# Bond constants behind the first subtraction, urgencies for each pair of tiles, and matmuls of zeros in the head

### Which function is being tuned?

```python
disp = (x @ W_disp)...; val = (x @ W_val)...          # x: layer-normed tokens
strain = disp_win - disp[:, :, :, None, :]            # 64 window places, 16 heads, 16 values
bond_act = gelu(strain @ W_strain + rel_emb @ W_pos)
bond_logits = (bond_act @ W_bond)[..., 0]
damage_act = gelu(strain @ W_dmg + b_dmg)
damage = sigmoid((damage_act @ W_dmg_out)[..., 0] + b_dmg_out[0])
weights = softmax(where(cmask, bond_logits - 10.0 * damage, -inf))
out = (sum over the window of weights * val_win) @ W_cproj
x = x + out
# feed-forward on layernorm(x), xr and xk mixed with the token before:
x = x + sigmoid(xr @ W_r.T) * (square(relu(xk @ W_k.T)) @ W_v.T)
```

### Which lines change?

The constants `band`, `unit` and `posev` may be planned after subtraction 0, which no longer waits for `pos` and `cbd32`; the first bond matmuls and the first tanh wait for them instead, and the logits wait for `own` only in the groups that read it. TensorE multiplies `s_wb`, still all zeros, into the damage logits' bank: 28 matmuls of 512 columns at the start, then 8, 2 and 4 behind the transposes of the halo and of tiles 0 and 1. `URGENT` has eight columns in place of three, `AGE` is 5 in place of 2, `FRONT` 5 in place of 7, and most strings of `SIDE` are others. Modelled durations and times of the head are others too.

```diff
--- before.py
+++ after.py
@@ -22,6 +22,7 @@
 FIRST = [sum(TILES[:c]) for c in range(NCH)]
 GROUPS = [(c, i) for c in range(NCH) for i in range(4 * TILES[c])]
 NGR = len(GROUPS)
+OWN_DMG, OWN_BOND = 4 * TILES[0] - 1, 3 * TILES[0]
 BASE = [4 * f for f in FIRST] + [NGR]
 WIDTH = [128 * n for n in TILES]
 FED = [(2 * s, 2 * s + 1) for s in range(7)] + [(14,), (15,)]
@@ -40,7 +41,7 @@
 AHEAD = 1
 AHEAD_BOND = 1
 PAIRS = 0
-AGE = 2
+AGE = 5
 AGED = "str smax ssum snorm app appev btr bev cp x2 ln2 ln2s ytr yev"
 TUNE = ("AGE", "PAIRS")
 CHUNK = [c for c in range(NCH) for _ in range(TILES[c])]
@@ -85,12 +86,12 @@
 
 
 SIDE = {
-    "appev": "adaaadadaaaddaaad",
-    "bev": "adddddddddddadddd",
-    "lnev": "ddddddaaaaddddddd",
-    "stev": "dddddaddaadddaadd",
-    "valev": "daddddadddddadaaa",
-    "yev": "dadddddaaddddddad",
+    "appev": "ddadaaddddaadadda",
+    "bev": "ddddddadddddddddd",
+    "lnev": "addaaadadddaaddaa",
+    "stev": "ddddaaddaaaadaaaa",
+    "valev": "adddddadddddaadaa",
+    "yev": "dddaaaadadddaadaa",
 }
 
 
@@ -121,42 +122,45 @@
 
 
 URGENT = {
-    "app": (36, 18, 53),
...
-    "bev": (20, 20, 20),
...
-    "yev": (21, 20, 21),
...
+    "app": (56, 1, 5, 2, 53, 56, 56, 58),
...
+    "band": (44, 43, 44, 44, 44, 44, 43, 59),
+    "bev": (4, 12, 12, 12, 7, 39, 11, 45),
...
+    "unit": (9, 18, 43, 1, 1, 9, 15, 44),
...
+    "yev": (16, 19, 19, 19, 29, 31, 31, 34),
...
 }
-FRONT = 7
+FRONT = 5
 FEED = "mix k kev r rth kv ffn fin"
 
 
@@ -164,7 +168,7 @@
 
     name, i = key[0], key[1] if len(key) > 1 else 0
     t = FED[i][0] if name in FEED.split() else FIRST[i] if name in "disp dispev dsd dsdev stp stev sexp".split() else 0 if name == "weight" else i
-    return 0 if t < 4 else 2 if t >= 12 else 1
+    return max(t, 0) // 2
 
 
 def urgency(key, rank):
@@ -204,42 +208,42 @@
             since_chunk[key] = key[1] / 2
 
 
-    add(("cident",), "act", 0.3, (), (), (), 6.5)
-    add(("cbdsd",), "act", 0.3, (), (), (), 10.0)
+    add(("cident",), "act", 0.3, (), (), (), 7.6)
+    add(("cbdsd",), "act", 0.3, (), (), (), 8.0)
     for h in range(2):
-        add(("cwd", h), "act", 1.0, (), (), (), 12.0 + 2 * h)
-    add(("cbd32",), "act", 0.3, (("dsd0ev", 1),))
-    add(("band",), "dve", 1.8, (("cident",), ("ln", HALO)))
-    add(("unit",), "dve", 2.6, (("cident",), ("ln", 0)))
-    add(("pos",), "pe", 0.5, (("cwd", 1),), ("Q",))
-    add(("posev",), "dve", 3.0, (("pos",), ("band",), ("unit",), ("lns", TILES[0] - 1)), (), (("pos",),))
-    add(("own",), "act", 0.3, (("posev",), ("dsd0ev", 1)))
+        add(("cwd", h), "act", 1.0, (), (), (), 12.3 + 1.2 * h)
+    add(("cbd32",), "act", 0.4, (("cwd", 1),))
+    add(("band",), "dve", 1.4, (("cident",), ("sub", 0)), (), (), 0.0)
+    add(("unit",), "dve", 2.4, (("cident",), ("sub", 0)), (), (), 0.0)
+    add(("pos",), "pe", 0.7, (), ("Q",), (), 11.0, 30.0)
+    add(("posev",), "dve", 3.2, (("pos",), ("sub", 0)), (), (("pos",),), 0.0)
+    add(("own",), "act", 0.3, (("posev",),), (), (), 0.0, 5.0)
 
     for G in range(NGR):
         c, g, q = group(G)
         l = row_of(G)
-        before = () if G else (("posev",), ("cbd32",))
+        before = (("cwd", 1),) if G == 0 else (("pos",), ("cbd32",), ("cbdsd",)) if G == 1 else ()
         if G == BASE[c]:
             before += (("dsdev", c),) if c else (("dsd0ev", 0), ("dsd0ev", 1))
         add(("sub", G), "dve", 0.1 + 2.15 * columns_of(G) / 4096, before, (f"rd{G % ND}",))
         add(("gelu", G), "act", 0.05 + 3.55 * columns_of(G) / 4096, (("sub", G),), (), (), 0.0, 60.0)
-        before = (("gelu", G),) if G else (("gelu", G), ("own",))
+        before = (("gelu", G),) + ((("own",),) if G == OWN_DMG else ())
         if q == 0 and (c or l):
             before += (("tanh", c, l - 1) if l else ("tanh", c - 1, 2 * TILES[c - 1] - 1),)
         add(("lgd", G), "pe", 0.6, before, (), (f"rd{G % ND}",), 0.0, 0.0)
         if q:
-            before = (("lgd", G),) + ((("snorm", FIRST[c - 1] - 1),) if c >= 2 else ())
+            before = (("lgd", G),) + ((("posev",),) if G == 1 else ()) + ((("snorm", FIRST[c - 1] - 1),) if c >= 2 else ())
             add(("tanh", c, l), "act", 0.585, before, (), (), 0.0, 0.0)
     for G in range(NGR):
         c, g, q = group(G)
         l = row_of(G)
         for u in range(4):
-            before = (("stev", c, blocks_of(G, u)[1] // 2),)
+            before = (("stev", c, blocks_of(G, u)[1] // 2),) + ((("unit",), ("band",), ("posev",)) if G == 0 else ())
             for k in range(2):
                 add(("arg", G, u, k), "pe", 0.22, before, ("P",) if k == 0 else (), (), 0.0, 0.0)
             add(("bg", G, u), "act", 0.904 if offsets_of(G) == 16 else 0.85, (("arg", G, u, 0), ("arg", G, u, 1)), (f"rb{G % NB}",) if u == 0 else (),
                 (("arg", G, u, 0),), 0.0, 55.0)
-        before = (("bg", G, 3),) if G else (("bg", G, 3), ("own",))
+        before = (("bg", G, 3),) + ((("own",),) if G == OWN_BOND else ())
         if q == 0 and (c or l):
             before += (("comb", c, l - 1) if l else ("comb", c - 1, 2 * TILES[c - 1] - 1),)
         add(("lgb", G), "pe", 0.6, before, (), (f"rb{G % NB}",), 0.0, 0.0)
@@ -254,7 +258,7 @@
                 add(("ldx", t), "sp", 0.1, (("lns", t - 1 if t > 4 else 0),) + begun)
                 add(("ln", t), "dve", 1.8, (("ldx", t), ("lns", t - 2)), (), (), 0.0, 10.0)
             else:
-                add(("ln", t), "dve", 1.8, ((("lns", t - 2),) if t > 0 else ()) + begun, (), (), 6 + 2 * (t + 1), 10.0)
+                add(("ln", t), "dve", 1.8, ((("lns", t - 2),) if t > 0 else ()) + begun, (), (), (6.8, 8.2, 9.6, 14.5, 16.0)[t + 1], 10.0)
             add(("rs", ("ln", t)), "pool", 0.65, (("ln", t),), (), (), 0.0, 0.0)
             add(("lns", t), "dve", 0.8, (("rs", ("ln", t)),), ("T", slot_of(t)) if c else ("T",), (), 0.0, 10.0)
             add(("trl", t), "pe", 0.55, (("lns", t), ("cident",)), ("Q",), (("lns", t),), 0.0, 10.0)
@@ -284,7 +288,7 @@
             if m == 0 and c > 1:
                 begun += (("lgb", BASE[c - 1] - 1),)
             add(("stp", c, m), "pe", 0.3, begun, ("Q",), ("disp",) if m == 2 * TILES[c] - 1 else (), 0.0, 10.0)
-            add(("stev", c, m), side("stev", c), took("stev", c), (("stp", c, m),) + ((("unit",), ("posev",)) if c == 0 else ()), (), (("stp", c, m),), 0.0, 10.0)
+            add(("stev", c, m), side("stev", c), took("stev", c), (("stp", c, m),), (), (("stp", c, m),), 0.0, 10.0)
 
     for c in range(NCH):
         for ts in range(TILES[c]):
@@ -975,8 +979,8 @@
                 if G >= ND:
                     e.wait_ge(p_dmg, G - ND + 1)
                 elif G == 0:
-
                     e.wait_ge(a_wd, 2)
+                elif G == 1:
                     e.wait_ge(a_small, 2)
                     e.wait_ge(*filled_by(("pos",)))
                 if G == BASE[c]:
@@ -1215,6 +1219,8 @@
             elif nm == "gelu":
                 G = st[1]
                 e.wait_ge(v_arg, G + 1)
+                if G == 0:
+                    e.wait_ge(l_const, 5 * 16)
                 at = s_ring[:, 4096 * (G % ND):4096 * (G % ND) + columns_of(G)]
                 e.activation(out=at, in_=at, func=AF.Gelu, bias=s_bdmgc[:, 0:1]).then_inc(a_dmg, 1)
             elif nm == "bg":
@@ -1244,6 +1250,8 @@
             elif nm == "tanh":
                 _, c, l = st
                 e.wait_ge(p_dmg, BASE[c] + 2 * l + 2)
+                if c == 0 and l == 0:
+                    e.wait_ge(*emptied(("pos",)))
                 if c >= 2 and l == 0:
                     e.wait_ge(*weighed(FIRST[c - 1] - 1))
                 e.activation(out=combined(c, l), in_=logits(0).rearrange("p (s n) -> p s n", n=128), func=AF.Tanh, scale=0.5,
@@ -1302,7 +1310,14 @@
                 e.wait_ge(*emptied(HOLDER[b, n - 1]))
             return b
 
+        def keep_busy(n):
+
+            for _ in range(n):
+                e.matmul(logits(0), s_wb[:, 0:128], s_wb[:, 0:512], start=True, stop=True)
+
         loaded = set()
+        e.wait_ge(v_init, 1)
+        keep_busy(28)
         e.wait_ge(a_ident, 1)
         for st in PLAN["pe"]:
             nm = st[0]
@@ -1318,6 +1333,8 @@
                 for cb in range(8):
                     i = e.transpose(TB[b][:, cb * w:cb * w + w], s_tok[USE[("lns", t)][0]][0:w, cb * 128:cb * 128 + 128], s_ident[0:w, 0:w])
                 i.then_inc(full[b], 1)
+                if t < TILES[0]:
+                    keep_busy({HALO: 8, 0: 2}.get(t, 4))
             elif nm == "val":
                 _, t, h = st
                 src, row, pitch, off, w = normed(t)
@@ -1405,8 +1422,9 @@
                 if q == 0 and l:
                     e.wait_ge(a_tanh, l)
                 if G == 0:
+                    e.wait_ge(a_small, 2)
+                if G == OWN_DMG:
                     e.wait_ge(a_own, 1)
-                    e.wait_ge(a_small, 2)
                 e.wait_ge(a_dmg, G + 1)
```

(43 more changed lines are left out.)

### Where does the old version spend its time?

How to read it: one execution, slowest core, us unless ns; L and a number is a source line. 1 busy time by engine, 2 the same in 40 slices (tenths; PEclk the granted TensorE clock), 3 DMA queues, 4 the chain that set the end, 5 groups by cost and what they waited for, 6 DMA issues and landing times.

```text
span 712.9 us, 17074 instructions; the slowest of 8 cores (706.3 to 712.9 us)
## 1 busy us (share of the span) xinstructions
PE 591.9 (83%) x5578; PEld 320.3 (45%) x5667; DVE 526.5 (74%) x761; ACT 607.2 (85%) x537; POOL 142.5 (20%) x141
## 2 busy tenths in 40 slices
PE   1599767697899988889888988898798978998995
PEld 1344233353544455444454445454354435445553
DVE  5777456889876988788767989857966685278673
ACT  2399999999999999999889999999999988774411
POOL 2242202411061200420023110222012101310223
PEclk9989996999999999999999999999999999999999
DMA  7949984600145020731135112271007200741401
GB/s 226 144 74 192 198 142 91 177 2 31 60 126 142 16 76 1 171 112 46 46 67 164 39 59 74 58 213 43 3 1 198 85 2 1 209 110 55 104 31 60
DMA packets 58149, 65.03 MB, mean 91 GB/s; under 512 B 36419, under 2 KB 37843, under 8 KB 58068
## 3 DMA queue, kind: packets, MB, share of 16 engines
q1 hardware_dynamic: 48932, 44.45, 23.1%
q0 software_dynamic: 8208, 19.14, 13.4%
q10 hardware_dynamic: 928, 0.34, 0.2%
HBM read 56.71 MB, written 17.96 MB: 105 GB/s over the span
## 4 chain that ended last, share of the span: by engine, by line
PE 54%; issue 15%; ACT 13%; DVE 11%; DMA 3%; POOL 1%; SPq 0%; another core or an unknown queue 0%; DVEq 0%; ACTq 0%; POOLq 0%
PE ps_q L1391 11%; ACT s_bring L1229 9%; PE ps_q L1515 8%; PE ps_q L1494 6%; PE ps_q L1527 6%; PE ps_q L1330 5%; PE ps_q L1540 5%; PE ps_x L1445 4%; DVE s_ring L990 3%; ACT s_ring L1219 3%; PE ps_x L1418 2%; DMA s_xt<-xs 2%; PE ps_q L1483 1%; PE ps_q L1359 1%; DVE s_bst L920 1%
## 5 line engine op out<-in xcount | busy, mean ns | idle before, releaser
L1229 ACT ACTIVATE s_bring<-ps_q 128x1024 bf16<-128x1024 f32 (+1 forms) x256 | 249.9, 1032 | 20.3 <-PE ps_q L1391 17.5
L1219 ACT ACTIVATE s_ring<-s_ring,s_bdmgc 128x4096 bf16<-128x4096 bf16 x64 | 235.4, 3679 | 4.1 <-DVE s_ring L990 4.1
L1391 PE MATMUL ps_q<-s_band,s_S 128*128 128x512 bf16 (+1 forms) x458 | 147.3, 390 | 44.2 <-ACT s_bring L1229 28.0
L990 DVE TENSOR_TENSOR s_ring<-s_D 128x4096 bf16<-128x4096 bf16 x64 | 149.3, 2334 | 27.1 <-PE ps_x L1418 18.2
L791 POOL TENSOR_TENSOR s_rs<-s_ve,s_mhalf 128x1 f32<-128x1 f32 (+2 forms) x34 | 34.2, 1005 | 341.6 <-DVE s_ve L925 341.5
L1391 PEld LDWEIGHTS ps_q<-s_band,s_S 128*128 128x128 bf16 x512 | 45.1, 98 | 114.1 <-issue 90.8
L1515 PE MATMUL ps_q<-s_xk,s_wk 128*128 128x256 bf16 (+1 forms) x576 | 60.4, 264 | 4.0 <-DVE s_comb L1017 1.8
L1540 PE MATMUL ps_q<-s_wv,s_kact 128*128 128x512 bf16 x249 | 58.7, 378 | 5.6 <-issue 4.1
L775 POOL TENSOR_TENSOR s_x<-s_th,s_x 128x512 f32<-128x512 f32 x30 | 40.3, 1347 | 102.0 <-DVE s_th L1114 101.8
L1527 PE MATMUL ps_q<-s_wr,s_xr 128*128 128x512 bf16 x248 | 58.4, 379 | 2.4 <-DVE s_th L1114 1.3
L1494 PE MATMUL ps_q<-s_wcp,s_stageS 128*128 128x512 bf16 x249 | 58.5, 379 | 2.2 <-ACT s_stageS L1262 1.2
(11 more groups left out here) (142 smaller groups left out, 828.5 us busy)
## 6 DMA issues: line engine op xcount, KB each, us to landing
s_x<-xs SPq DMA_DIRECT2D x18, 512.0 KB, 6.4
s_v<-VALbuf SPq DMA_DIRECT2D x16, 512.0 KB, 5.5
s_e<-Ebuf SPq DMA_DIRECT2D x32, 256.0 KB, 4.8
out<-s_x POOLq DMA_DIRECT2D x15, 512.0 KB, 4.4
s_xt<-xs SPq DMA_DIRECT2D x14, 512.0 KB, 4.6
VALbuf<-s_stageS SPq DMA_DIRECT2D x16, 256.0 KB, 4.3
Ebuf<-s_w SPq DMA_DIRECT2D x16, 256.0 KB, 3.9
s_wval<-W_val POOLq DMA_DIRECT2D x8, 256.0 KB, 10.1
```

Of the source, the lines that this page charges most:

```text
L990: e.tensor_tensor(AP(s_ring[:, :].tensor, 4096 * (G % ND), [[ND * 4096, 128], [2 * w, n], [w, 2], [1, w]]), AP(d, first, [[row, 128], [ste ...
L1219: e.activation(out=at, in_=at, func=AF.Gelu, bias=s_bdmgc[:, 0:1]).then_inc(a_dmg, 1)
L1229: e.activation(out=AP(s_bring[:, :].tensor, 4096 * (G % NB) + 64 * u, [[NB * 4096, 128], [32, 2], [256, n], [1, 32]]), in_=AP(ps_q[:, :].t ...
L1391: e.matmul(BANK[b][:, 0:n], s_S[c % 2][:, 128 * slot:128 * slot + 128], s_band[:, 512 * g:512 * g + n], start=True, stop=True).then_inc(fu ...
```

### How fast was the old version?

| | |
|---|---|
| median of 3 executions | 713.69 us (713.38 to 714.72) |
| the profiled execution, its own time | 714.48 us |
| its span, slowest core (all cores 706.3 to 712.9) | 712.9 us |
| ScalarE busy | 607.2 us (85%) |
| TensorE busy | 591.9 us (83%) |
| VectorE busy | 526.5 us (74%) |
| GpSimd busy | 142.5 us (20%) |
| chain that ended last | PE 54%, issue 15%, ACT 13%, DVE 11%, DMA 3% |

### What did the forecast say?

The prediction took ScalarE to bound the kernel between 40 and about 620 us. Its terms, -4.5 for the head, +2 for copies and -2 for order at the end, summed to -4.5 us; it forecast 709.2 us, range 701 to 718.

### What happened to the run time?

The kernel needs nearly the same time, 0.41% more.

Slower: the median of seven executions is 717.93 us (717.04 to 718.52), against 715.06 us (713.38 to 717.37) for seven of the kernel before. The ratio is 1.0041, 95% interval [1.0025, 1.0057]. The forecast was 709.2 us.

The account below looks back on a forecast made before the run.

Parts of the forecast that it names:

- two microseconds back in the last 90 us: Last 90 us, where ScalarE works only 40.95 of 93 us: the new order was to change the time by -2 us.
- ScalarE 4.5 us ahead out of the head: Head: ScalarE gets work earlier and is counted 4.5 us ahead at 36.3 us, entering the sum as -4.5.
- the disp matmuls: Head: zeros ahead of the sixteen 320-column matmuls, which took 4.43 us, were to bring back about 2.0 us.
- +2 for copies: ScalarE: copies added by the side strings, 8.3 us, perhaps 6 before 620 us, count +2 us net of waits.
- two gelus cover the constants: Head: 6.4 us of constants now delay the bond side, but two gelus of 3.7 us were to cover them.
- The counter-case of the prediction: ScalarE's bound stretch: copies lie wholly there, new order fills no wait, 8.3 - 4.5, about 717.5 us; slower overall 0.28.
- The zeros and the clock: Rival: zeros make the granted clock fall earlier, already 0.70 from 30 to 40 us; no size given; slower overall 0.28.

### Why was the prediction wrong?

**Main cause.** The change loses its time in the last stretch, from the start of the last softmax exponential to the end: 57.1 us after against 54.0 us before, on each of the eight cores. All that the change does ahead of it comes out even: the exponential starts at a median of 656.3 us over the cores, before at 656.2. Four kernels with the old order of this stretch have 54.0 to 54.3 us on their slowest cores, counting the kernel before, and five with the new one have 57.1 to 58.0, whatever was done to zeros, copies or bond matmuls. One thing in the new order stands out in the profile. VectorE's products `s_xk` and `s_xr` of the last two tiles stand right behind an `ffn` step (line 1118, VectorE's product at the end of the feed-forward), and each `ffn` releases an addition on GpSimd. The products in the last stretch, of the kernel after and then of before (count: shortest/median/longest ns):

```profile
L1100 DVE SCALAR_TENSOR_TENSOR s_xk<-s_xr,s_muk,s_y x16: 341/349/1374, 679.8 to 697.3; 128x128 bf16<-128x128 bf16 x16
L1100 DVE SCALAR_TENSOR_TENSOR s_xr<-s_xr,s_mur,s_y x16: 335/342/1386, 684.2 to 702.6; 128x128 bf16<-128x128 bf16 x16
```

```profile
L1096 DVE SCALAR_TENSOR_TENSOR s_xr<-s_xr,s_mur,s_y x21: 345/348/479, 658.7 to 697.6; 128x128 bf16<-128x128 bf16 x16, 128x256 bf16<-128x256 bf16 x5
L1096 DVE SCALAR_TENSOR_TENSOR s_xk<-s_xr,s_muk,s_y x16: 344/346/353, 676.8 to 695.5; 128x128 bf16<-128x128 bf16 x16
```

Exactly four products take 1.37 to 1.39 us instead of 0.35, on every core of the kernel after and on none of before. They start at 681.77, 684.45, 698.39 and 701.09 us, each 0.03 to 0.05 us behind the start of an addition on GpSimd, and end just behind it:

```profile
681.73 1.26 POOL L779 TENSOR_TENSOR s_x<-s_th,s_x 128x512 f32<-128x512 f32 x1 [5.92 <-DVE s_th L1118]
684.41 1.27 POOL L779 TENSOR_TENSOR s_x<-s_th,s_x 128x512 f32<-128x512 f32 x1 [1.41 <-DVE s_th L1118]
...
698.36 1.27 POOL L779 TENSOR_TENSOR s_x<-s_th,s_x 128x512 f32<-128x512 f32 x1 [7.08 <-DVE s_th L1118]
701.04 1.27 POOL L779 TENSOR_TENSOR s_x<-s_th,s_x 128x512 f32<-128x512 f32 x1 [1.42 <-DVE s_th L1118]
```

The Trainium skill, SBUF — State Buffer, "Who interferes with whom", says that a VectorE instruction with two inputs in SBUF and a GpSimd instruction that reads SBUF lock each other out for a whole instruction, by whichever starts first. The trace agrees, with 1.37 us for a product that otherwise takes 0.35. Whether it costs anything is read from the chain that ended last, of the kernel after and then of before (start and length in us; "issue" is time in which the engine waited for nothing that the profile shows):

```profile
681.58 1.17 DVE s_xk L1100 x2
...
684.72 1.03 issue
685.74 0.60 DVE s_xr L1100 x2
686.35 0.61 DVE s_xt L1073
...
687.20 3.73 PE ps_q L1534 x64
...
698.47 1.23 issue
699.70 0.60 DVE s_xr L1100 x2
700.30 0.61 DVE s_th L1118
...
701.16 1.95 PE ps_q L1534 x32
```

```profile
680.67 1.89 PE ps_q L1515 x32
...
682.62 3.40 PE ps_q L1494 x15
686.02 1.79 PE ps_q L1515 x32
```

Before, TensorE carries this part of the chain from one group of matmuls to the next. After, it goes through VectorE, and through three of the four blocked products, each 1.02 us longer than usual; the fourth ends behind the point where the chain goes back to TensorE. These three extra microseconds are not the cost of the clash, though, since TensorE has other matmuls to do during most of them. What it can cost is read from TensorE. First, its waits in the last stretch that name VectorE, after and then before (total us, times, longest us), then its busy time from the exponential to the last matmul, after and before:

```profile
PE ps_q L1534 <- DVE s_xt L1073: 0.9, 1, 0.9
PE ps_q L1534 <- DVE s_th L1118: 0.7, 1, 0.7
PE ps_q L1522 <- DVE s_tokT L941: 0.3, 1, 0.3
```

```profile
PE ps_q L1515 <- DVE s_xk L1096: 0.8, 1, 0.8
```

```profile
659.40:710.20 50.80, 47.80 (x395) 26.29 (x392) 31.97 (x63) 15.64 (x25) 11.17 (x12) 1.00 0.19 58
```

```profile
658.90:706.70 47.80, 45.96 (x373) 27.20 (x377) 29.75 (x69) 16.05 (x27) 11.15 (x12) 1.00 0.21 62
```

The 3.0 us arise while TensorE works; behind its last matmul both kernels take 6.3 us. TensorE stands still for 3.0 us of the 50.8 after, and before for 1.5 of the 47.7 on the cores whose trace has all 379 matmuls (the core shown lacks six). Only two of these waits stand behind blocked products: 0.90 us at 687 us and 0.74 us at 701 us. Counted from the start of a group of matmuls to the start of the next, the two groups with such a wait take 4.67 us each, where groups of their kind elsewhere in the stretch take 3.45 and 3.6, so 1.2 and 1.1 us are lost. The clash is thus worth at most 1.6 to 2.3 us of the 3.1, an estimate from these rows. The rest is the order itself: at the exponential the new order has sixteen more projection matmuls (3.6 us) and two more small groups (0.9 us) left, where the old one had 3.8 us more of `k` matmuls, which is 0.7 us more work; and it has more short waits between groups.

So it is shown that the loss arises in the last stretch, and nine kernels tie its length to the order there. How much of it the clash makes up is an estimate from the traces and stays untested, as no run put the products ahead of the `ffn` steps. A longer stretch without any clash is possible too: with the constants behind the first subtraction but the old tables, the stretch took 58.1 to 58.7 us with no product above 0.5 us, as TensorE had 51 us of matmuls left in it against 46 before.

**The first step that failed: two microseconds back in the last 90 us.** The prediction expected the new order to shorten that part, because ScalarE works only 40.95 of 93 us there. It had no row for it: a low busy share says that ScalarE isn't the limit there, and not that another order is shorter. TensorE, busy for 80.00 of these 93 us, and in the new order VectorE are the limit. The term was forecast as -2 and measured as +3.1 behind the last exponential. With the other terms as forecast the sum would be +0.6 us, so this step alone turns the sign.

**The second step: ScalarE 4.5 us ahead out of the head.** The single pieces came: the disp matmuls gave back 2.1 us (forecast 2.0), and the first gelu starts at 27.0 us instead of 32.7. But the sum was mis-sized. At 36.3 us, where the prediction counted 4.5 us, ScalarE is 3.1 us ahead (14.03 against 10.94 us of work), and at 50 us only 1.4 (25.57 against 24.13); medians over all cores are 2.7 and 1.0. Ahead of the last exponential the prediction's terms, -4.5 for the head and +2 for copies, add up to -2.5 us, and +0.1 was measured. The prediction let two gelus cover the constants; in fact the bond side starts 16.6 us later (first bond gelu at 46.59 us against 29.98), and ScalarE waits in between:

```profile
27.00 3.71 ACT L1225 ACTIVATE s_ring<-s_ring,s_bdmgc 128x4096 bf16<-128x4096 bf16 x1 [3.34 <-DVE s_ring L994]
31.66 7.32 ACT L1225 ACTIVATE s_ring<-s_ring,s_bdmgc 128x4096 bf16<-128x4096 bf16 x2 [0.95 <-DVE s_ring L994]
40.21 0.59 ACT L1217 ACTIVATE s_stageS<-ps_q 64x512 bf16<-64x512 f32 x1 [1.23 <-PE ps_q L1347]
```

With only the first two subtractions and gelus moved ahead of the constants, by hand and in the old order, the kernel took 1.0071 [1.0047, 1.0095] of the time before. At 50 us ScalarE had done 4.8 us less work there, and the last exponential started 4.9 us later (medians over the cores). An early first gelu is worth nothing by itself when it pushes out the other half of the same engine's work.

**The copies.** They were counted nearly right (8.3 us forecast; their groups took about 9 us more, and ScalarE's busy time rose by 8.1), and they fitted into time that was free: at the last exponential ScalarE has done 8.5 us more at nearly the same point of time. The largest piece of that free time stood right ahead of the exponential, where ScalarE loads its table, before and then after:

```profile
657.65 1.28 ACT L1257 ACT_TABLE_LOAD   x1 [7.43 <-DVE s_comb L1017]
```

```profile
658.09 1.28 ACT L1265 ACT_TABLE_LOAD   x1 [0.41 <-DVE s_comb L1021]
```

Whether fewer copies would gain anything in an order made for them is open. Giving them back to VectorE at their planned starts raised ScalarE's waits for bond matmuls from 15.2 to 22.7 us and the ratio to 1.0158 [1.0135, 1.0182]; giving them to ScalarE in the kernel before raised it to 1.035 [1.0324, 1.0376]. The counter-case of the prediction, 717.5 us because the copies lie wholly on ScalarE, has almost the measured time of 717.93 us and not its cause: that agreement is luck.

**The zeros and the clock.** The prediction feared that zeros bring an earlier fall of the granted clock, and was half right. A granted clock below 1.00 does come early, 0.50 in the stretch of 14 to 16 us and 0.70 in that of 16 to 18, and the mean clock of the cores falls from 0.973-0.982 without zeros to 0.965-0.974 with them, but the time does not follow: the ratio is 1.0034 [1.0021, 1.0046] without them and 1.0041 with them, and 0.9997 [0.9984, 1.0009] when they alone are added to the kernel before.

**One long wait in the middle.** At 125 us ScalarE waits 3.27 us for a bond unit that stands behind sixteen disp matmuls on TensorE, which take 3.62 us there. With that unit put ahead of them the next one waited 4.77 us, and the kernel took 1.007 [1.0052, 1.0088] of the time before. Such a wait was not a cost that could be taken off the sum.

### What carries over to other kernels?

Split a change of order at a milestone that both kernels share, such as the last exponential, and compare the length behind it on all cores; a stretch that is 54.0 us on all eight cores of one kernel and 57.1 on all eight of the other shows the place of the loss sooner than any sum of busy time. Where VectorE products of two SBUF operands stand behind a step that releases GpSimd, look whether the two start together; putting the releases behind the products is the remedy to try, and no run here tried it. Price such a clash by the waits of the engine that the chain otherwise runs on, here 0.90 and 0.74 us, and not by the sum of what the blocked instructions lost, here four times 1.02 us. Work that an engine gets earlier counts only if its total by a later time rises: read the busy sum at that time, not the start of the first instruction.

### What did the runs show of the hardware?

A VectorE product of two SBUF operands that starts 0.03 to 0.05 us behind a GpSimd addition of 1.27 us takes 1.37 us instead of 0.35, four times on each of the eight cores, and it ends 0.15 us behind the addition's end. The same four stand in each of the four other kernels with this order of the last stretch.

The granted clock in the profile's rows reads 1.00 in the first 12 us, yet the first zeros run at half rate. The weight loads between them, from TensorE's timeline of the kernel after:

```profile
3.25 0.15 PEld L1316 LDWEIGHTS ps_x<-s_wb 128*128 128x128 bf16 x1 [0.28 <-issue]
3.67 0.15 PEld L1316 LDWEIGHTS ps_x<-s_wb 128*128 128x128 bf16 x1 [0.28 <-issue]
...
7.04 3.34 PEld L1316 LDWEIGHTS ps_x<-s_wb 128*128 128x128 bf16 x16 [0.23 <-issue]
```

They stand 0.43 us apart at first (512 columns at 1.2 GHz), and from 7.04 us on sixteen take 3.34 us, 0.21 us each (2.4 GHz); TensorE had worked without a break since 2.44 us. The Trainium skill, TensorE: Matmul & The Clock Gate, "What's actually happening", says that the low rate is what an idle TensorE starts from and that activity lifts it; the trace agrees, with spacings of 0.43 and then 0.21 us, while the recorded clock reads 1.00 for both.
